# A fused macaron block: another order of the attention's second products, of its partial sums and of its row-maximum units

## The chip, the cores and the metric

One core of a Trainium2 chip runs the whole kernel. The metric is the device time of one execution in microseconds (us). It was measured three times: 918.79, 920.57 and 920.89, median 920.57.

## The reference

The input `x` is 16 sequences of 512 tokens with 128 features, float32. With `ln` a layer norm without weights:

```python
x = x + 0.5 * ffn(ln(x))      # ffn(z) = z @ int4(kernel) + bias + (z @ a) @ b
x = x + attn(ln(x))           # 16 heads of 64, causal
x = x + 0.5 * ffn(ln(x))      # the same weights again
```

The attention computes queries from `Wq`, and keys and values from a latent of 32 features (`Wkv_down`, then `Wk_up` and `Wv_up`), a causal softmax over 512 keys, and the projection `Wout`.

## The kernel before

The weights of keys and values are folded into those of the queries and of the output, so each head works in the 32 latent features. A score is a product with the keys as weights and 123 rows, in which a high and a low part of the queries, the causal mask and the negated row maximum are stacked. It comes out with keys on the partitions and queries on the free axis, and its exponential needs no further subtraction.

The work is a software pipeline over the 16 sequences, written out by hand for five engines (PE is TensorE, DVE VectorE, ACT ScalarE, POOL GpSimd, SP SyncE, which issues the DMAs). `rounds` runs `one_round(t)` for t from -2 to 16. Round t holds the attention of sequence t (`attend`), the row maxima of sequence t+1 (`top`), the first feed-forward part and the queries and keys of t+2 (`prep`) and the output projection and second feed-forward part of t-1 (`end`). A full round has all four; round 0 has no `end`, round 14 no `prep`, and round 15 neither `top` nor `prep`.

A round has 16 steps (`STEPS`). Step s = 4g + j is head group g (four heads) against key block j (128 keys); with causality 512, 384, 256 or 128 queries are left. In it

- PE makes the scores (`score`, L741): four products of 512 columns for j = 0, four of 384 for j = 1, two of 512 (two heads each) for j = 2, one of 512 (four heads) for j = 3. Each waits until the exponential two scores back has emptied its bank. ACT takes the exponential (`exp`, L592) into `first_probs` (j = 0, two buffers) or `later_probs` (one buffer for each other j).
- POOL zeroes what lies above the diagonal (`affine_select`, L515, "select s") and counts `p_ready`.
- PE multiplies the latents with the tile (`weigh_latents`, L754, called W and the step here), with weights of 32 columns, four heads side by side, into `y_bank`. It counts `pv_done`.
- POOL adds `later_probs` of j = 1 and j = 2 onto `first_probs` of the group (`add_probs`, L482), in halves of two heads (`part` 0 and 1). The first add of a group waits for `pv_done` of its j = 0; all four must be there before PE sums this tile over the keys.
- That sum, and that of j = 3 by itself, is `weigh_ones` (L771): 32 and 8 products with `group_ones` as weights, 32 columns again, into `den_bank`.

Each engine does its list in order. On PE a step is cut into slots between the scores: score 0, slot 0, score 1, slots 1 and 2, score 2, slots 3 and 4, score 3, slot 5. `A_AT[s]` lists the slots of the max units of step s (41 per round, and one more at step 0): one product of 512 columns, or two of 384 and 128 or 256 and 256, into a ring of three banks (`max_unit`, L808), which DVE reduces (L1038). `WEIGH[j]` lists how many steps back the tiles lie that W takes in a step of that j, `WEIGH_ONES[j]` the same for the ones, `WEIGH_SLOT[j]` the slot of both. The "front" units (`front_at`: steps 0, 1, 4, 5, 8, 9, 11, 13, 14) and the tail (`TAIL_AT`: 7, 10, 12) come at a step's end; the projection (`project_out`, L866) is in step 7 and needs all four results of `scale_y` (L497).

`ADD_AT` holds (j, part, step, at): the add is in steps 4g + step, ahead of POOL's select (`at` 0) or behind it (`at` 1). `SCALE_AT[g]` is the step ahead of whose select POOL scales group g of the sequence before. ACT's `read_y` (L599) copies `y_bank` to `y_sb` in steps 1, 5, 9 and 13, between its exponentials, after the scaling of that group's old content:

```python
def read_y(off, g):
    wait_batch(act, pv_done, t, off, STEPS, TT * (g + 1))
    wait_batch(act, y_normed, t, off - 1, G, g + 1)
```

The statistics for layer norms go through POOL as four small instructions each (`scale_and_bias`, L449 to L454, in steps 2 and 8 behind the select; `first_rstd`, L458 to L463, in step 14 ahead of it), and `x2b` (L541) and `xb` (L532) are larger POOL instructions in steps 10 and 0.

Of the kernel before, what the change touches and what calls it, by code (L numbers as in the profile page):

```python
# [74 lines left out]

A_AT = [[], [0], [0, 3, 4, 5], [2], [0, 1, 2, 2, 4], [0, 4], [1], [2, 5], [1, 1, 2], [0, 2, 4, 5], [0, 2, 3, 5], [], [0, 2, 2, 3], [3, 5], [0, 0, 2, 5], [0, 0, 0, 3]]
assert sum(len(at) for at in A_AT) == A_UNITS - 1 and len(A_AT) == STEPS


FIRST_A_AT = [[], [0], [0, 3, 4, 5], [2], [0, 1, 2, 2, 4], [0, 4], [1], [2, 5], [1, 1, 2], [0, 2, 4, 5], [0, 2, 3, 5], [], [0, 2, 2, 3], [3, 5], [0, 0, 2, 5], [0, 0, 0, 3]]
assert [sum(len(at) for at in table) for table in (A_AT, FIRST_A_AT)] == [A_UNITS - 1] * 2
assert len(FIRST_A_AT) == STEPS


def units_at(t):

    return FIRST_A_AT if t == -1 else A_AT

# [17 lines left out]
MASK_AT = [1, 4, 7, 10]  # L108
TAIL_AT = [7, 10, 12]
LAG = 2  # L110
WEIGH = [[], [3, 2], [2], [2]]
WEIGH_SLOT = [0, 1, 1, 0]
WEIGH_ONES = [[], [2], [6], []]
PARTS = 2
ADD_AT = [(1, 0, 2, 0), (1, 1, 3, 0), (2, 0, 3, 1), (2, 1, 4, 0)]
NORM_AT = [4, 10]
NORM_TILES = [[0, 1], [2, 3], [], []]
FIRST_TILES = [[0], [1], [2], [3]]
SCALE_AT = [4, 5, 6, 6]
LAST_WEIGH = [[], [3, 2], [], [3, 2]]  # L120
LAST_ONES = [[], [2, 5], [], []]
LAST_ADD_AT = [(1, 0, 3), (1, 1, 3), (2, 0, 4), (2, 1, 4)]
WIDE_FROM = GROUP_SCORES
Y_READ = max(lag for r, lags in enumerate(WEIGH) for lag in lags if (r - lag) % TT == TT - 1)
INVERT_AT = [2]
# [5 lines left out]
def macaron_block(nc, x, wq, wkv_down, wk_up, wv_up, wout, ffn_w, ffn_bias, ffn_a, ffn_b, out):  # L131
    ctx = ExitStack()
    with ctx:  # L133
# [256 lines left out]
        def _(pool):  # L390
# [51 lines left out]
            def one_round(t, par):  # L442
# [22 lines left out]
                def close_y(i):  # L465

                    tile = slice(i * P, (i + 1) * P)
                    wait_batch(pool, y_free, t, -1, G, G)
                    wait_batch(pool, den_made, t, -1, G, i + 1)
                    nc.gpsimd.tensor_tensor(y_norm[:, :, tile], y_sb[:, :, tile], y_norm[:, :, tile],  # L470
                                            ALU.mult).then_inc(y_normed, 1)
# [12 lines left out]
                def adds(s, behind):  # L484

                    for j, part, step, at in ADD_AT:
                        if at == behind and (s - step) % TT == 0:
# [5 lines left out]
                def scale_y(g):  # L493
                    wait_batch(pool, den_made, t, -1, G, g + 1)
                    if g == 0:
                        wait_batch(pool, y_free, t, -1, G, G)
                    nc.gpsimd.tensor_tensor(y_norm[:, g, :], y_sb[:, g, :], y_norm[:, g, :], ALU.mult).then_inc(y_normed, 1)  # L497

                for s in range(STEPS):
# [4 lines left out]
                    for g in range(G):  # L504
                        if attend and end and s == SCALE_AT[g]:
                            scale_y(g)
                    if end and not attend and s == SCALE_AT[0]:
                        close_y(0)
# [170 lines left out]
        def _(pe):  # L679
# [41 lines left out]
            def one_round(t, par):  # L721
# [24 lines left out]
                def weigh_latents(off, s):  # L746
                    g, j = divmod(s, TT)
                    wait_batch(pe, p_ready, t, off, STEPS, s + 1)
                    if s == 0:
                        wait_batch(pe, lat_landed, t, off, DMA, DMA)  # L750
                    if j == 0:
                        wait_batch(pe, y_free, t, off, G, g)
                    for e in range(HG):
                        last = nc.tensor.matmul(y_bank[e * LD:(e + 1) * LD, j * P:L], lat[(par + off) % 2][:, j, :],  # L754
                                         probs_of(s)[:, e, 0:L - P * j], start=(j == 0), stop=(j == TT - 1))
                    last.then_inc(pv_done, 1)
# [128 lines left out]
                for s in range(STEPS):  # L885
                    tiles = units_of(t, s) if top else []

                    def weigh_steps(slot):

                        for lag in WEIGH[s % TT] if slot == WEIGH_SLOT[s % TT] else []:  # L890
                            off, back = (0, s - lag) if s >= lag else (-1, s - lag + STEPS)
                            if t + off < B - 1 and (attend if off == 0 else end):
                                weigh_latents(off, back)
                        for lag in WEIGH_ONES[s % TT] if slot == WEIGH_SLOT[s % TT] else []:
                            off, back = (0, s - lag) if s >= lag else (-1, s - lag + STEPS)
# [302 lines left out]
```

## Time and profile before

| | |
|---|---|
| the profiled execution's own time | 918.79 us |
| its span | 916.7 us |
| mean granted TensorE clock | 0.972 |
| PE busy | 852.5 us, 93% |
| weight loads (PEld) busy | 569.3 us, 62% |
| POOL busy | 733.7 us, 80% |
| DVE busy | 645.4 us, 70% |
| ACT busy | 549.5 us, 60% |

Weight loads overlap products. The ends of products are modelled, so a busy PE may be waiting inside a product's bar; the distance from one start to the next tells more. Shares over the span mix the filling and emptying of the pipeline with the steady rounds.

### The profile page before, as it was taken

The numbers are of one execution on the slowest core, as the hardware profiler recorded it, in microseconds if no ns is written. First come the engines' busy times: TensorE is split into PE (matmuls) and PEld (weight loads), VectorE is DVE, ScalarE is ACT, GpSimd is POOL, SyncE is SP. The second block draws the span as 40 slices with busy tenths as digits, with TensorE's granted clock in tenths as the row PEclk, the third lists the DMA queues.
The fourth block names the chain that finished last, engine by engine and source line by source line (L and its number), as shares of the span: only waits on it lengthen the run. The fifth ranks groups of instructions, "written<-read, shape, count | busy, mean of one in ns | idle before, by whom it ended". The sixth has DMA issues, their size and how long they took to land. (4 is left out here: it accounts for less than half of the span.)

```text
span 916.7 us, 21574 instructions
## 1 busy us (share of the span) xinstructions
PE 852.5 (93%) x7710; PEld 569.3 (62%) x7710; DVE 645.4 (70%) x1818; ACT 549.5 (60%) x1113; POOL 733.7 (80%) x834
## 2 busy tenths in 40 slices
PE   5688999999999999999999999999999999999874
PEld 4445666666666666666576666666566666666543
DVE  3397677677778677678768677778767767767544
ACT  4435666657667566757666565756756565646560
POOL 4305789898989989898989989898988989788642
PEclk9788999999999999999999999999999999999995
DMA  4555351524435251523535251533535151430000
GB/s 100 121 122 122 71 126 30 124 55 101 107 82 125 59 115 49 126 68 88 120 82 126 54 117 39 124 85 83 124 71 137 35 117 46 106 79 14 13 24 11
DMA packets 77545, 77.88 MB, mean 85 GB/s; under 512 B 9392, under 2 KB 51136, under 8 KB 77440
## 3 DMA queue, kind: packets, MB, share of 16 engines
q1 hardware_dynamic: 76640, 75.45, 35.5%
q8 instruction: 61, 1.00, 0.5%
q10 hardware_dynamic: 800, 1.07, 0.4%
q14 instruction: 44, 0.36, 0.1%
HBM read 9.90 MB, written 8.39 MB: 20 GB/s over the span
## 5 line engine op out<-in xcount | busy, mean ns | idle before, releaser
L482 POOL TENSOR_TENSOR first_probs<-first_probs,later_probs 128x768 f32<-128x768 f32 x240 | 371.7, 1558 | 23.8 <-PE bank L754 23.8
L592 ACT ACTIVATE later_probs<-bank 128x384 f32<-128x384 f32 (+1 forms) x448 | 230.8, 538 | 152.4 <-PE bank L741 151.3
L741 PE MATMUL bank<-q_stack,keys 123*128 123x512 f32 (+1 forms) x704 | 308.6, 464 | 9.8 <-ACT first_probs L592 8.3
L1038 DVE TENSOR_REDUCE maxima<-bank 128x1 f32<-128x512 f32 (+1 forms) x384 | 255.3, 683 | 65.6 <-PE bank L808 65.3
L808 PE MATMUL bank<-keys,q_stack 122*128 122x512 f32 (+3 forms) x1024 | 254.9, 336 | 11.2 <-DVE maxima L1038 2.8
L808 PEld LDWEIGHTS bank<-keys,q_stack 122*128 122x128 f32 x1024 | 180.6, 192 | 101.7 <-issue 40.7
L592 ACT ACTIVATE first_probs<-bank 128x512 f32<-128x512 f32 x256 | 139.8, 594 | 106.4 <-PE bank L741 102.5
L1038 DVE TENSOR_REDUCE block_max<-bank 128x4 f32<-128x512 f32 x256 | 174.0, 680 | 39.1 <-PE bank L808 38.4
L741 PEld LDWEIGHTS bank<-q_stack,keys 123*128 123x128 f32 x704 | 128.2, 191 | 72.0 <-ACT first_probs L592 33.7
L515 POOL TENSOR_SCALAR_AFFINE_SELECT later_probs<-later_probs 128x512 f32<-128x512 f32 x192 | 125.6, 655 | 54.6 <-ACT later_probs L592 54.6
L754 PE MATMUL bank<-later_probs,lat 128*32 128x384 f32 (+2 forms) x1536 | 110.2, 389 | 0.7 <-POOL later_probs L515 0.7
L771 PEld LDWEIGHTS bank<-first_probs,group_ones 128*32 128x32 f32 x2048 | 58.2, 110 | 40.2 <-issue 35.5
L497 POOL TENSOR_TENSOR y_norm<-y_sb,y_norm 128x512 f32<-128x512 f32 x60 | 77.1, 1297 | 2.3 <-ACT first_probs L592 1.7
L866 PE MATMUL bank<-w_out,y_norm 128*128 128x128 f32 x512 | 63.7, 285 | 8.5 <-POOL y_norm L497 4.8
L771 PE MATMUL bank<-first_probs,group_ones 128*32 128x128 f32 x2048 | 68.0, 273 | 3.8 <-DVE first_probs L1057 3.8
L837 PE MATMUL bank<-xn_t,w_query 128*128 128x512 f32 x128 | 69.2, 627 | 1.3 <-ACT xn_t L639 0.8
L866 PEld LDWEIGHTS bank<-w_out,y_norm 128*128 128x128 f32 x512 | 61.3, 199 | 13.4 <-issue 13.3
L754 PE MATMUL bank<-first_probs,lat 128*32 128x512 f32 x512 | 69.3, 614 | 0.0
L754 PEld LDWEIGHTS bank<-later_probs,lat 128*32 128x32 f32 x1536 | 37.3, 109 | 43.5 <-issue 28.5
L646 ACT ACTIVATE q_high<-bank 128x512 fp32r<-128x512 f32 x64 | 38.3, 599 | 29.8 <-PE bank L837 29.8
L1075 DVE STREAM_SHUFFLE y_norm<-den_inv 128x128 f32<-128x128 f32 x240 | 53.9, 301 | 0.0
L515 POOL TENSOR_SCALAR_AFFINE_SELECT first_probs<-first_probs 128x512 f32<-128x512 f32 x64 | 41.6, 651 | 14.4 <-ACT first_probs L592 14.4
(123 smaller groups left out, 821.5 us busy)
## 6 DMA issues: line engine op xcount, KB each, us to landing
q_stack<-q_high SPq DMA_DIRECT2D x256, 128.0 KB, 2.4
q_stack<-q_low SPq DMA_DIRECT2D x128, 128.0 KB, 2.5
out_dram<-x SPq DMA_DIRECT2D x32, 256.0 KB, 2.5
x_in<-in_L_attn_x_bld_dram SPq DMA_DIRECT2D x16, 256.0 KB, 3.3
x_back<-out_dram SPq DMA_DIRECT2D x16, 256.0 KB, 2.9
keys<-keys_staged SPq DMA_DIRECT2D x15, 192.0 KB, 2.5
keys<-keys_staged SPq DMA_DIRECT2D x30, 96.0 KB, 2.4
lat<-lat_staged SPq DMA_DIRECT2D x16, 64.0 KB, 1.9
```

The costliest lines, as they stand in the source:

```text
L482: nc.gpsimd.tensor_tensor(total, total, later_probs[j - 1][:, heads], ALU.add).then_inc(added, 1)
L497: nc.gpsimd.tensor_tensor(y_norm[:, g, :], y_sb[:, g, :], y_norm[:, g, :], ALU.mult).then_inc(y_normed, 1)
L515: nc.gpsimd.affine_select(out=diag, in_=diag, compare_op=ALU.is_ge, fill=0.0, base=0, pattern=[[0, HG], [1, n]], channel_multiplier=-1).th ...
L592: nc.scalar.activation(probs_of(s)[:, e:e + heads, 0:n], score_bank(t, u)[:, 0:heads * n].rearrange("p (e q) -> p e q", e=heads), ACT.Exp) ...
L741: nc.tensor.matmul(score_bank(t, u)[:, 0:heads * n], keys[par][:, PLAIN_BLOCK[j], :], q_stack[par][:, first:first + heads, j * P:L], start ...
L754: last = nc.tensor.matmul(y_bank[e * LD:(e + 1) * LD, j * P:L], lat[(par + off) % 2][:, j, :], probs_of(s)[:, e, 0:L - P * j], start=(j == ...
L771: last = nc.tensor.matmul(den_bank[e * LD:(e + 1) * LD, 0:P], group_ones[:, g * TT + i, :], probs_of(s)[:, e, (i - j) * P:(i - j + 1) * P] ...
L808: last = nc.tensor.matmul(bank[:, col:col + n], q_stack[1 - par][0:KC, half * HALF + h, j * P:(j + 1) * P], keys[1 - par][0:KC, blocks, :] ...
L837: last = nc.tensor.matmul(bank[:], w, xn_t[:], start=True, stop=True)
L866: last = nc.tensor.matmul(out_tile(t, i), y_norm[:, g, i * P:(i + 1) * P], w_out[:, g, :], start=(g == 0), stop=(g == G - 1))
L1038: nc.vector.tensor_reduce(out, seg, AX.X, ALU.max).then_inc(a_free, 1)
L1075: last = nc.vector.stream_shuffle(y_norm[:, g, i * P:(i + 1) * P], den_inv[:], [g * TT + i] * LD)
```

## The change

Five tables of the schedule get other values. `A_AT` places the 41 max units on other steps and slots, and `FIRST_A_AT`, for round -1, likewise. By `WEIGH` every tile is now multiplied exactly two steps after its scores, where before block 2 was taken three steps after, together with block 3. By `WEIGH_ONES` both sums over the keys are taken in steps 4g + 1: block 3 of two steps back and block 0 of five steps back; before, block 0 came in the step after, six steps back. `WEIGH_SLOT` places them in slot 1, for j = 3 in slot 3. By `ADD_AT` all adds of block 1 are in POOL's step 4g + 2, of block 2 in 4g + 3, one half ahead of the select and one behind. `SCALE_AT` puts three scalings in step 5 and one in step 6. The last sequence's own tables (`LAST_WEIGH` and the others) stay.

```diff
-A_AT = [[], [0], [0, 3, 4, 5], [2], [0, 1, 2, 2, 4], [0, 4], [1], [2, 5], [1, 1, 2], [0, 2, 4, 5], [0, 2, 3, 5], [], [0, 2, 2, 3], [3, 5], [0, 0, 2, 5], [0, 0, 0, 3]]
+A_AT = [[], [0, 1, 1], [0, 2, 2, 3], [2], [3, 4], [0, 0, 1], [5], [1, 3], [1], [0, 1, 4, 5], [0, 0, 1, 2, 3], [5, 5], [0, 1, 3, 4], [1, 4, 5], [0, 2, 4], [1, 2, 3]]
...
-WEIGH = [[], [3, 2], [2], [2]]
-WEIGH_SLOT = [0, 1, 1, 0]
-WEIGH_ONES = [[], [2], [6], []]
+WEIGH = [[2], [2], [2], [2]]
+WEIGH_SLOT = [1, 1, 1, 3]
+WEIGH_ONES = [[], [2, 5], [], []]
 PARTS = 2
-ADD_AT = [(1, 0, 2, 0), (1, 1, 3, 0), (2, 0, 3, 1), (2, 1, 4, 0)]
+ADD_AT = [(1, 0, 2, 0), (1, 1, 2, 1), (2, 0, 3, 0), (2, 1, 3, 1)]
...
-SCALE_AT = [4, 5, 6, 6]
+SCALE_AT = [5, 5, 5, 6]
```

`FIRST_A_AT` changes exactly as `A_AT` does.

## Rows read from the trace of the kernel before

**Rows 1.** Window sums, round 6 and GpSimd's stretch in it: window, us, busy (instructions), clock.
```profile
383.42:435.42 52.00, 50.68 (x479) 34.16 (x478) 38.54 (x112) 33.19 (x70) 46.61 (x51) 1.00 0.39 91
390.65:406.29 15.64, 14.97 (x149) 8.83 (x141) 13.35 (x54) 9.59 (x20) 15.16 (x16) 1.00 0.33 85
```

**Rows 2.** Timeline of PE: start us, us, what; first scores of rounds 1 and 14.
```profile
123.42 0.63 PE L741 MATMUL bank<-q_stack,keys 123*128 123x512 f32 x2
...
799.68 0.63 PE L741 MATMUL bank<-q_stack,keys 123*128 123x512 f32 x2
```

**Rows 3.** Timeline of PE, steps 2 to 4 of round 6.
```profile
389.46 1.07 PE L754 MATMUL bank<-first_probs,lat 128*32 128x512 f32 x8
390.35 1.06 PE L771 MATMUL bank<-first_probs,group_ones 128*32 128x128 f32 x32
391.33 0.50 PE L741 MATMUL bank<-q_stack,keys 123*128 123x512 f32 x1
...
392.43 0.39 PE L741 MATMUL bank<-q_stack,keys 123*128 123x512 f32 x1
392.75 0.85 PE L754 MATMUL bank<-later_probs,lat 128*32 128x384 f32 x8
393.53 0.51 PE L808 MATMUL bank<-keys,q_stack 122*128 122x512 f32 x1
393.87 0.40 PE L741 MATMUL bank<-q_stack,keys 123*128 123x512 f32 x1
```

**Rows 4.** Timelines of POOL, ACT and PE between W0 and the projection, round 6.
```profile
390.65 1.83 POOL L482 TENSOR_TENSOR first_probs<-first_probs,later_probs 128x768 f32<-128x768 f32 x1 [0.44 <-PE bank L754]
...
400.80 0.59 ACT L599 ACTIVATE y_sb<-bank 128x512 f32<-128x512 f32 x1
...
403.81 2.53 POOL L497 TENSOR_TENSOR y_norm<-y_sb,y_norm 128x512 f32<-128x512 f32 x2
...
406.49 3.81 PE L866 MATMUL bank<-w_out,y_norm 128*128 128x128 f32 x32 [0.37 <-POOL y_norm L497]
```

**Rows 5.** Timeline of PE, steps 0 and 1 of round 6.
```profile
383.42 0.63 PE L741 MATMUL bank<-q_stack,keys 123*128 123x512 f32 x2
384.50 0.98 PE L741 MATMUL bank<-q_stack,keys 123*128 123x512 f32 x2 [0.45 <-ACT first_probs L592]
385.32 0.27 PE L785 MATMUL bank<-identity,maxima 128*32 128x128 f32 x1
...
387.56 0.61 PE L741 MATMUL bank<-q_stack,keys 123*128 123x384 f32 x2
```

**Rows 6.** Timeline of PE, steps 10, 13 and 14 of round 6.
```profile
417.28 1.07 PE L754 MATMUL bank<-first_probs,lat 128*32 128x512 f32 x8
...
427.02 0.44 PE L741 MATMUL bank<-q_stack,keys 123*128 123x384 f32 x1
427.30 0.40 PE L808 MATMUL bank<-keys,q_stack 122*128 122x512 f32 x1
427.53 0.34 PE L741 MATMUL bank<-q_stack,keys 123*128 123x384 f32 x1
427.71 0.40 PE L808 MATMUL bank<-keys,q_stack 122*128 122x384 f32 x2
427.95 1.04 PE L839 MATMUL bank<-xn_t,wkv 128*96 128x512 f32 x2
...
429.64 1.06 PE L754 MATMUL bank<-first_probs,lat 128*32 128x512 f32 x8
430.52 1.06 PE L771 MATMUL bank<-first_probs,group_ones 128*32 128x128 f32 x32
```

**Rows 7.** Timeline of POOL: first add of groups 2 and 3, and the instruction behind the last.
```profile
418.47 1.83 POOL L482 TENSOR_TENSOR first_probs<-first_probs,later_probs 128x768 f32<-128x768 f32 x1 [1.00 <-PE bank L754]
...
427.17 0.64 POOL L515 TENSOR_SCALAR_AFFINE_SELECT first_probs<-first_probs 128x512 f32<-128x512 f32 x1
...
431.83 1.83 POOL L482 TENSOR_TENSOR first_probs<-first_probs,later_probs 128x768 f32<-128x768 f32 x1
...
439.09 0.64 POOL L515 TENSOR_SCALAR_AFFINE_SELECT first_probs<-first_probs 128x512 f32<-128x512 f32 x1
```

**Rows 8.** Waits of the whole run, who waited for whom: us in total, times, longest.
```profile
PEld bank L741 <- ACT first_probs L592: 33.7, 88, 1.1
```

More of the change, by code:

```diff
@@ L73, in nth @@
     return DMA // 2, DMA - DMA // 2 * par
-A_AT = [[], [0], [0, 3, 4, 5], [2], [0, 1, 2, 2, 4], [0, 4], [1], [2, 5], [1, 1, 2], [0, 2, 4, 5], [0, 2, 3, 5], [], [0, 2, 2, 3], [3, 5], [0, 0, 2, 5], [0, 0, 0, 3]]
+A_AT = [[], [0, 1, 1], [0, 2, 2, 3], [2], [3, 4], [0, 0, 1], [5], [1, 3], [1], [0, 1, 4, 5], [0, 0, 1, 2, 3], [5, 5], [0, 1, 3, 4], [1, 4, 5], [0, 2, 4], [1, 2, 3]]
 assert sum(len(at) for at in A_AT) == A_UNITS - 1 and len(A_AT) == STEPS
-FIRST_A_AT = [[], [0], [0, 3, 4, 5], [2], [0, 1, 2, 2, 4], [0, 4], [1], [2, 5], [1, 1, 2], [0, 2, 4, 5], [0, 2, 3, 5], [], [0, 2, 2, 3], [3, 5], [0, 0, 2, 5], [0, 0, 0, 3]]
+FIRST_A_AT = [[], [0, 1, 1], [0, 2, 2, 3], [2], [3, 4], [0, 0, 1], [5], [1, 3], [1], [0, 1, 4, 5], [0, 0, 1, 2, 3], [5, 5], [0, 1, 3, 4], [1, 4, 5], [0, 2, 4], [1, 2, 3]]
 assert [sum(len(at) for at in table) for table in (A_AT, FIRST_A_AT)] == [A_UNITS - 1] * 2
```

## The prediction

> **What bounds the kernel now.** I read the window sums first, for one steady round: TensorE 50.68 us busy of 52.00, GpSimd 46.61, VectorE 38.54, ScalarE 33.19, granted clock 1.00 [rows 1]. The reader should see two full engines, not one. Then the timeline, for the period: the first scores of rounds 1 and 14 start at 123.42 and 799.68 us, 13 rounds of 52.02 us [rows 2]. Whatever the change does to a steady round is therefore paid 13 times in full.
>
> I cut the round at two places, from the end of the latents' product of key block 0 of group 0 ("W0", step 2; group 1's is W4, and so on) at 390.35 [rows 3] to the start of the output projection at 406.49 [rows 4], and from there to the next W0.
>
> Part A lasts 16.14 us. GpSimd is busy for 15.16 of the 15.64 us from 390.65 to 406.29 [rows 1]: its adds begin when W0 is counted done (390.65) and the last `scale_y` ends at 406.34, 0.15 us before the projection starts [rows 4]. Part A is GpSimd's time. Part B lasts 52.00 - 16.14 = 35.86 us. There GpSimd has slack, and TensorE's queue, in its own order, sets the pace, with some waits for ScalarE. At the round's start two first scores and then two more take from 383.42 to 384.50 to 385.32, although the first pair is shown busy for most of it [rows 5]. A 512-column product costs 0.23 us (427.30 to 427.53) and a 384-column score 0.18 (427.53 to 427.71) [rows 6], so the second pair starts 1.08 - 0.46 = 0.6 us late.
>
> **The change, part by part.** No instruction is added or removed on any engine. Only TensorE's and GpSimd's orders change, and through `A_AT` VectorE's a little.
>
> *Array shape.* `weigh_latents` and `weigh_ones` use weights of 32 columns, everything around them 96 or 128. Before, each group has three stretches of such products (steps 4g+2, 4g+3, and 4g+5 for two key blocks with ones); after, it has four, as block 2 moves to step 4g+4. A stretch pays for its borders. A score before one takes 392.43 to 392.75 = 0.32 instead of 0.23. The stretch of 384 columns takes 0.78, where 512 columns followed by more of the same shape take 0.89 (389.46 to 390.35), so 0.67 for its columns and 0.11 to leave. The product behind takes 0.34 instead of 0.23 [rows 3, 6]. Together 0.31 us per stretch, 1.24 per round, of which one (step 4) lies in part A.
>
> TensorEngine Tiling (Array Packing), section Key Properties, of the Trainium skill says that a change of tiling mode, unlike a change of tile, drains the engine. The borders in the rows agree in kind. If a drain were the remainder of a product shown 0.51 long and followed after 0.34, twice a stretch, an estimate by that rule is 0.3 to 0.5 us per stretch, and with 0.5 the four would cost 2.0 instead of 1.24 per round, 10 us more in the run.
>
> *Ones a step earlier.* The ones over the summed first tile (32 products, 390.35 to 391.33 = 0.98, 0.87 without leaving [rows 3]) move from step 4g+6 behind W4g+4 to step 4g+5. For group 3 that is from step 2, in part A, to step 1, in part B: +0.87 in B.
>
> *Max units.* Of the 41, part A holds 14 before and 12 after; B gets two more at 0.24 (427.71 to 427.95, [rows 6]): +0.47.
>
> *Waits that go.* The new stretch of step 0 stands between the second and third score, where 0.6 us were waited: -0.6. In steps 8 and 12 it does the same for about 0.2 each; that is an estimate, from 33.7 us in 88 such waits of the weight loads over the run, 0.4 us each [rows 8], less what is only the load itself. Bounds 0 and 0.4.
>
> *GpSimd.* Second halves of the adds move from steps 3 and 4 to behind the select of steps 2 and 3. The adds' amount per group is the same. `scale_y(0)` moves behind the last add and select 4, all still ahead of `scale_y(3)`: between W0 and the projection stand the same four adds, four selects, four small statistics operations and four scalings. So part A keeps its end, less 0.15 us that select 2 waits for ScalarE behind 0.98 us of ones no longer there. TensorE has 0.87 + 0.47 - 0.31 = 1.0 us less to do in A, and that gain is only a longer wait for GpSimd: A = 16.0. The extra wait of the group 0 ones for their adds lies inside it too.
>
> *The new wait.* The ones over the summed tile need all four adds. Before, GpSimd has four steps for them: from W8's start at 417.28 to the ones at 430.52 are 13.2 us, and the adds are over at 427.17 [rows 6, 7]. After, it has three. I walk through B in five pieces, each taken from the same stretch before plus what moves in or out.
> 1. Projection to W8: 417.28 - 406.49 = 10.79, +0.87 (ones of group 1 now ahead), +0.31, max units 8 and 8, -0.2 = 11.77.
> 2. W8 to the ones of group 2. TensorE would come after 427.02 - 0.11 - 417.28 = 9.63, -0.87, +2 units 0.47, +0.31, -0.2 = 9.34. GpSimd starts its adds 1.19 after W8's start and ends 8.70 later (418.47 to 427.17 [rows 7]), less 0.18 (select 10 no longer waits), plus 0.15 to be seen: 9.86. The later decides: 9.86, a wait of 0.5. Behind it stand all scores of that step.
> 3. From there to W12: 429.64 - 426.91 = 2.73, +0.87, one unit less: 3.36.
> 4. W12 to the ones of group 3. TensorE: 387.56 + 52.00 - 0.11 - 429.64 = 9.81 [rows 5, 6], -0.87, +0.24, +0.31, -0.6 = 8.89. GpSimd: adds begin 2.19 after W12's start, behind the statistics of `first_rstd`, and last 431.83 to 439.09 = 7.26, plus 0.15 = 9.60: a wait of 0.7. That these statistics are no earlier I take from select 13, ahead of them, which follows the last exponential of step 13, now behind the ones.
> 5. To W0's end: 390.35 - 387.45 = 2.90, +0.87 = 3.77.
>
> Sum 38.36 against 35.86: +2.50. With A at -0.15 a steady round costs +2.35 us. Uncertain are the two new waits (0 to 1.2 together, if GpSimd's chain starts a microsecond earlier than before; 2 if it starts one later) and the vanishing ones (0.6 to 1.4).
>
> The other rounds: 0 and 14 lack the tail or the preparation, so GpSimd is light; I take the borders alone, 1.3 each (0 to 2.4). The prologue's max units and the last round, which keeps its own tables, I take at 0 (-1 to +1; nothing in the rows moves there but the place of the scalings).
>
> 13 x 2.35 + 2.6 = 33.2. From the profiled execution's own 918.8: 952.0. The median of the runs before stands 1.8 above that execution; the predicted median is 953. DMA I cost at nothing: keys and queries land before their use in both orders, with the same issues.
>
> The page Trainium Kernel Development and Optimization, section Performance Expectations, of the Trainium skill warns that matmul busy time is a bad metric since matmuls are pipelined. The 0.6 us of waiting inside "busy" agrees [rows 5]. By that rule TensorE has more to regain than the 1.3 us it shows idle, which is the third rival.
>
> **The rivals.**
> - *Borders only.* GpSimd keeps up and the two new waits are nil: -1.2 per round, so 1.15 x 13 + 2.6 = 17.6, median 938. For it: GpSimd has 52.00 - 46.61 = 5.4 us free per round. Against: those lie ahead of the adds, not among them.
> - *ScalarE's knot.* `read_y` of group 0 in step 5 reuses what `scale_y(0)` read. It runs at 400.80 [rows 4]; the scaling would now end near 402.0, one add and one select later, with the last exponential of step 5 queued behind `read_y`, then select 5 and the later scalings. TensorE arrives there about 0.7 later than before, so I cost it at 0. If it bites it lengthens A by up to 1 us: +13, median 966.
> - *Faster.* The stretches fill waits for ScalarE. Over the run the loads of scores wait 33.7 us for the first tiles' exponentials alone [rows 8], 2.1 per round; borders of 1.24 would leave -0.9 per round, median 909. It decides by one point, whether the projection starts clearly less than 15.9 us after W0. Against: GpSimd's 15.16 busy of 15.64 [rows 1], unchanged in amount, and B's own +0.87 and +0.47.
> - *Nothing.* All borders lie under waits and the adds are in time: about 920.
>
> **How the numbers follow.** My forecast (945 to 960) 0.5, borders only (932 to 945) 0.22, the knot or larger waits for GpSimd (960 to 972) 0.17, faster 0.07, nothing 0.04. Within 0.3% (2.8 us, about what a measurement of this kernel can tell from no change) I put 0.04, faster 0.07, slower 0.89. The range, to hold it 8 times in 10: 934 to 966.
>
> The clock I leave at full speed: it is 1.00 in this round, and the waits that come are shorter than the 1.08 us pair already there [rows 1, 5].
>
> **What would show it.** A period near 54.3 us between first scores of rounds. Sixteen stretches of 32-column products per round instead of twelve, about 0.3 us each at the borders. The ones of groups 2 and 3 held up by GpSimd's `first_probs` add, 0.5 and 0.7 us. The projection still 0.15 us behind the last scaling, and 16.0 us after W0. No 0.6 us wait in step 0. I am wrong if the projection comes earlier, if the ones never wait for GpSimd, or if the period is at or under 52.

## The result and the profile after

Before the change the kernel takes 919.68 us (median of 4 runs, 916.20 to 920.89), after it 953.07 us (median of 4, 951.41 to 955.14). The ratio is 1.038, with a 95% interval of 1.035 to 1.040: slower by 33 us. The profiled execution of after took 955.86 us, of which the span is 953.8; that of before 918.79, with a span of 916.7.

The busy times of the page of after (busy us, share of the span, instructions), and the windows of round 6 and of GpSimd's stretch in it:

```profile
PE 867.4 (91%) x7710; PEld 563.8 (59%) x7710; DVE 662.9 (70%) x1818; ACT 546.8 (57%) x1113; POOL 730.2 (77%) x834
...
399.74:453.90 54.16, 51.56 (x480) 33.74 (x476) 39.82 (x112) 33.00 (x70) 46.45 (x51) 1.00 0.38 88
408.81:424.23 15.42, 13.54 (x118) 7.48 (x118) 12.23 (x52) 9.52 (x20) 15.08 (x17) 1.00 0.25 67
```

The columns are those of [rows 1]. A round lasts 54.16 us where it lasted 52.00. GpSimd's and ScalarE's work in it is the same (46.45 against 46.61, 33.00 against 33.19), the clock is full in both. TensorE is shown 0.9 us busier, VectorE 1.3 (0.9 of it one copy that waits while it counts as busy; last section). No instruction was added: the 2.16 us are time in which the engines wait for one another, and what the borders of the new stretches cost TensorE, which its busy time does not tell apart.

Between the two spans lie 37.1 us. By the first scores of the rounds (before at 74.87, 123.42, 799.68 and 847.04; after at 79.35, 128.79, 833.43 and 883.27) they are: prologue +4.5, round 0 +0.9, rounds 1 to 13 together +28.4 (2.18 each), round 14 +2.5, and +0.9 behind it.

The timeline of PE of after, round 6 (start us, us, what, and in brackets the idle time ahead of it and who ended it):

```profile
399.74 0.73 PE L741 MATMUL bank<-q_stack,keys 123*128 123x512 f32 x2
400.40 0.64 PE L754 MATMUL bank<-later_probs,lat 128*32 128x256 f32 x8
400.97 0.98 PE L741 MATMUL bank<-q_stack,keys 123*128 123x512 f32 x2
401.79 0.28 PE L785 MATMUL bank<-identity,maxima 128*32 128x128 f32 x1
...
403.80 0.40 PE L771 MATMUL bank<-later_probs,group_ones 128*32 128x128 f32 x8
404.71 1.08 PE L771 MATMUL bank<-first_probs,group_ones 128*32 128x128 f32 x32 [0.51 <-POOL first_probs L482]
...
407.64 1.07 PE L754 MATMUL bank<-first_probs,lat 128*32 128x512 f32 x8
...
418.19 1.08 PE L771 MATMUL bank<-first_probs,group_ones 128*32 128x128 f32 x32 [0.19 <-POOL first_probs L482]
...
424.43 3.81 PE L866 MATMUL bank<-w_out,y_norm 128*128 128x128 f32 x32 [0.32 <-POOL y_norm L497]
...
436.13 1.07 PE L754 MATMUL bank<-first_probs,lat 128*32 128x512 f32 x8
...
445.53 0.40 PE L771 MATMUL bank<-later_probs,group_ones 128*32 128x128 f32 x8
445.90 1.08 PE L771 MATMUL bank<-first_probs,group_ones 128*32 128x128 f32 x32
...
449.29 1.07 PE L754 MATMUL bank<-first_probs,lat 128*32 128x512 f32 x8
```

The first four rows answer to [rows 5]. The second pair of scores starts 1.23 us after the first instead of 1.08, but 0.57 of it (400.40 to 400.97) is now the new stretch of latents' products; of the 0.6 us that were waited, 0.2 are left. The row at 404.71 is group 3's ones, held up by GpSimd; without the wait they would follow the eight before them, as at 445.90, 0.37 after their start. They follow after 0.91, so 0.5 us go to the wait alone, and 0.72 if counted, as the prediction counts, from when TensorE would have reached them (9.61 us from W12's start to the ones, against its 8.89). At 445.90 (group 2's ones) no wait is shown: GpSimd's add ends within 0.2 us of TensorE's coming. The row at 418.19 is group 0's ones, in part A; they too wait for GpSimd's adds, 0.19 us.

The timeline of POOL of after, which answers to [rows 7]:

```profile
437.31 1.83 POOL L482 TENSOR_TENSOR first_probs<-first_probs,later_probs 128x768 f32<-128x768 f32 x1 [1.43 <-PE bank L754]
...
445.80 0.64 POOL L515 TENSOR_SCALAR_AFFINE_SELECT first_probs<-first_probs 128x512 f32<-128x512 f32 x1
...
451.55 1.83 POOL L482 TENSOR_TENSOR first_probs<-first_probs,later_probs 128x768 f32<-128x768 f32 x1
...
458.81 0.63 POOL L515 TENSOR_SCALAR_AFFINE_SELECT first_probs<-first_probs 128x512 f32<-128x512 f32 x1
```

Group 2's adds begin 1.18 us after W8 and last 8.49, group 3's begin 2.26 after W12 and last 7.26. The ones start 0.10 and 0.09 after they end (445.90; and 458.90, the next round's row of the one at 404.71).

The waits of the whole run, after (who waited for whom: us in total, times, longest); the second row answers to [rows 8]:

```profile
PE bank L771 <- POOL first_probs L482: 11.2, 31, 0.6
...
PEld bank L741 <- ACT first_probs L592: 55.2, 120, 1.0
```

The first row has no counterpart before: its 31 waits are those of group 3's and group 0's ones, one each in most rounds. The second grew, from 33.7 us in 88 waits: the change filled part of the wait in step 0 and made others. A weight load's wait costs TensorE nothing while products ahead of it still run, so this row bears a sign, not a price.

### The profile page after: what moved, and what is told of

It reads as the page before. It is cut to its first block and busy times, and to the rows that moved or that the text cites. A ratio compares the mean times of both kernels' runs of the same rounds, so it can differ in the third digit from the quotient of the medians.

```text
span 953.8 us, 21574 instructions
## 1 busy us (share of the span) xinstructions
PE 867.4 (91%) x7710; PEld 563.8 (59%) x7710; DVE 662.9 (70%) x1818; ACT 546.8 (57%) x1113; POOL 730.2 (77%) x834
## 5 line engine op out<-in xcount | busy, mean ns | idle before, releaser
L741 PE MATMUL bank<-q_stack,keys 123*128 123x512 f32 (+1 forms) x704 | 304.8, 463 | 14.2 <-ACT first_probs L592 12.3
L1038 DVE TENSOR_REDUCE maxima<-bank 128x1 f32<-128x512 f32 (+1 forms) x384 | 259.1, 683 | 83.3 <-PE bank L808 81.8
L808 PE MATMUL bank<-keys,q_stack 122*128 122x512 f32 (+3 forms) x1024 | 246.4, 331 | 14.6 <-DVE maxima L1038 8.9
L808 PEld LDWEIGHTS bank<-keys,q_stack 122*128 122x128 f32 x1024 | 184.3, 194 | 91.9 <-DVE maxima L1038 47.4
L741 PEld LDWEIGHTS bank<-q_stack,keys 123*128 123x128 f32 x704 | 126.0, 190 | 124.5 <-ACT first_probs L592 55.2
L754 PE MATMUL bank<-later_probs,lat 128*32 128x384 f32 (+2 forms) x1536 | 122.5, 393 | 1.3 <-POOL later_probs L515 1.3
L771 PE MATMUL bank<-first_probs,group_ones 128*32 128x128 f32 x2048 | 70.5, 279 | 15.2 <-POOL first_probs L482 11.2
L771 PEld LDWEIGHTS bank<-first_probs,group_ones 128*32 128x32 f32 x2048 | 54.6, 111 | 27.6 <-POOL first_probs L482 22.8
L754 PEld LDWEIGHTS bank<-later_probs,lat 128*32 128x32 f32 x1536 | 31.1, 108 | 47.0 <-issue 26.4
```

The costliest lines, as they stand in the source:

```text
L741: nc.tensor.matmul(score_bank(t, u)[:, 0:heads * n], keys[par][:, PLAIN_BLOCK[j], :], q_stack[par][:, first:first + heads, j * P:L], start ...
L771: last = nc.tensor.matmul(den_bank[e * LD:(e + 1) * LD, 0:P], group_ones[:, g * TT + i, :], probs_of(s)[:, e, (i - j) * P:(i - j + 1) * P] ...
L808: last = nc.tensor.matmul(bank[:, col:col + n], q_stack[1 - par][0:KC, half * HALF + h, j * P:(j + 1) * P], keys[1 - par][0:KC, blocks, :] ...
L1038: nc.vector.tensor_reduce(out, seg, AX.X, ALU.max).then_inc(a_free, 1)
```

## The experiments

All times are medians beside runs of the kernel before on the same chip (917.8 to 919.0). "Period" is that of round 6, A and B its two parts as the prediction cuts them.

**The split alone.** Kernel before, with block 2's product a step earlier:

```diff
-WEIGH = [[], [3, 2], [2], [2]]
-WEIGH_SLOT = [0, 1, 1, 0]
+WEIGH = [[2], [2], [2], [2]]
+WEIGH_SLOT = [1, 1, 1, 0]
```

> The kernel before with only the latents' products split into four stretches per group (WEIGH all two steps back, slots 1, 1, 1, 0). Theory (borders of 0.31 us, partly paid by waits for ScalarE that they fill): part B gains 3 x 0.31 and loses 0.6 us of waiting in step 0 and about 0.2 each in steps 8 and 12, part A stays GpSimd's 16.1 us, so the period stays at 51.9 to 52.2 and the time at 918 to 923. Rival (a full drain at each change of shape, 0.5 us per stretch, nothing filled): period 54.0, time 946.

Measured: 918.0 us, ratio 0.999 (0.9975 to 1.0004), period 52.04, A 16.14, B 35.90. Net, the four new stretches cost nothing. From the projection to W8, with the stretch of step 8, it is 10.95 us (10.79 before), from W8 to W12, with that of step 12, 12.47 (12.36), from W12 to W0's end, with that of step 0, 12.48 (12.71), and A, with that of step 4, is the same. So step 0 gives back about what steps 8 and 12 cost. The rival's four drains of half a microsecond in a round, with nothing filled, would have shown as some 26 us.

**The ones late again.** Kernel after, with the ones of the summed tile in their old step:

```diff
-WEIGH_ONES = [[], [2, 5], [], []]
+WEIGH_ONES = [[], [2], [6], []]
```

> The changed kernel with the ones over the summed tile back in step 4g+6 (WEIGH_ONES as before); adds, scalings, splits and max units as changed. Theory (the earlier ones cost 0.87 us moved into part B and the waits for GpSimd's adds, 0.2 and 0.7 us): the period falls from 54.18 to 52.3 to 52.6 and the time to 928 to 932. Rival (the max-unit table against VectorE, or the borders, are the cost): period stays above 53.5, time above 944.

Measured: 941.3 us, ratio 1.025 (1.022 to 1.028), period 53.3, B 36.27, A 17.03. B lost 2.0 us, about as expected; A grew by 1.1, which was not, so that the period misses its range (52.3 to 52.6). The rounds differ: of rounds 1 to 13 six have an A of 17.0 and seven one of 17.2 to 17.3, and their mean period is 53.45. The timelines of PE, ACT and POOL of this kernel, in A:

```profile
414.47 1.06 PE L754 MATMUL bank<-first_probs,lat 128*32 128x512 f32 x8 [1.20 <-ACT y_sb L599]
...
413.72 0.60 ACT L599 ACTIVATE y_sb<-bank 128x512 f32<-128x512 f32 x1 [1.20 <-POOL y_norm L497]
...
412.34 3.77 POOL L497 TENSOR_TENSOR y_norm<-y_sb,y_norm 128x512 f32<-128x512 f32 x3
```

This is the knot of the rivals: W4 waits for ScalarE's `read_y`, which waits for the first of GpSimd's scalings, which `SCALE_AT` moved back. In the kernel after, TensorE comes to W4 later and does not meet it. Here it shows in the six rounds with the shorter A alone; in the seven others no wait of W4 for `read_y` is shown.

**The prologue's max units alone.** Kernel before, `FIRST_A_AT` replaced by the new table.

> The kernel before with only FIRST_A_AT changed, the max units of round -1. The traces show the first score of round 0 at 74.87 before and 79.35 after. Theory (the new order bunches max units against VectorE in that round): +3 to +4.5 us, time 923 to 925, periods unchanged at 52.0. Rival (start-up and clock differ from execution to execution): within 1.5 us of the kernel before.

Measured: 920.2 us, ratio 1.0023 (1.0008 to 1.0038). The period stays 52.0; round 0's first score is at 77.86. In the profiled executions that have the old table it is at 74.87 to 77.70 (7 of them, before among them), in those with the new at 77.86 to 79.87 (7). The means of the two groups are 76.9 and 79.0, so about 2 us of the 4.5 go with the table and the rest is what one execution differs from another; the median time rose by 1.2 us only. By the time the rival held (within 1.5 us of the kernel before), not the theory (+3 to +4.5).

**Both tables of max units alone.** Kernel before, `A_AT` and `FIRST_A_AT` replaced.

> The kernel before with both max-unit tables changed and nothing else. Theory (two more units in part B, 0.47 us, and the prologue's 4 us): period 52.3 to 52.7, time 928 to 933. Rival (units bunched against VectorE's reductions carry the loss): period 54 or more, time 950. Rival (they fill waits): period 52.0, time 924.

Measured: 965.3 us, ratio 1.052 (1.049 to 1.056), far outside what the theory said; of the rivals it is the one with a period of 54 or more whose numbers fit. This one part alone, in the old order of ones and adds, is slower than the whole change; periods vary from 54.7 to 57.1. B is 38.05 to 38.13 in nearly every round, and what varies is A, 16.6 to 18.8 (17.8 in round 6). Of the 2.2 us in B 1.4 lie between W12 and W0's end. The timelines of PE, DVE and POOL in step 0 of its round 3:

```profile
242.95 0.63 PE L741 MATMUL bank<-q_stack,keys 123*128 123x512 f32 x2
244.08 0.98 PE L741 MATMUL bank<-q_stack,keys 123*128 123x512 f32 x2 [0.50 <-ACT first_probs L592]
245.84 0.27 PE L785 MATMUL bank<-identity,maxima 128*32 128x128 f32 x1 [0.79 <-DVE maxima L1044]
...
244.55 0.18 DVE L1043 TENSOR_REDUCE maxima<-block_max 128x8 f32<-128x24 f32 x1
244.64 1.05 DVE L1044 COPY maxima<-block_max 128x8 f32<-128x8 f32 x1
...
244.39 2.51 POOL L482 TENSOR_TENSOR first_probs<-first_probs,later_probs 128x512 f32<-128x512 f32 x2
```

The step 0 wait stays (0.50), and behind it the transpose of the maxima waits 0.79 for a VectorE copy that takes six times its usual time (see the last section). Over the whole run (waits of PE; who waited for whom: us in total, times, longest):

```profile
PE bank L741 <- ACT first_probs L592: 39.7, 76, 1.5
PE bank L785 <- DVE maxima L1044: 9.6, 13, 0.8
```

Before, the first of these was 8.3 us in 19 waits, and the second did not exist. TensorE's waits for the ring of max units, on VectorE's reductions, did not grow (4.4 us, 4.7 before). So the loss shows as scores that wait for ScalarE's exponentials and as that copy; the reason which the rival gave for its numbers, units bunched against the reductions, is not what the waits show.

**Ones and adds alone.** Kernel before, with

```diff
-WEIGH_ONES = [[], [2], [6], []]
-ADD_AT = [(1, 0, 2, 0), (1, 1, 3, 0), (2, 0, 3, 1), (2, 1, 4, 0)]
+WEIGH_ONES = [[], [2, 5], [], []]
+ADD_AT = [(1, 0, 2, 0), (1, 1, 2, 1), (2, 0, 3, 0), (2, 1, 3, 1)]
```

> The kernel before with only ADD_AT and WEIGH_ONES changed: sums over the keys a step earlier, adds earlier; old splits, scalings and max units. By the account in pieces, part B would be 10.79+0.87, 9.86 and 9.60 from W8 and W12 to their ones (set by GpSimd), 2.73+0.87 and 3.77 = 38.5 us instead of 35.87, part A 16.0: period 54.3 to 54.6, time 947 to 953, as slow as the whole change, since max units and borders then lie under the waits for GpSimd. Rival (each part costs by itself, this one 0.87 and 0.9): period 53.7 or less, time 942 or less. Rival (the max-unit table carries the loss): period 52.5 or less, time under 927.

Measured: 958.6 us, ratio 1.045 (1.043 to 1.046), period 54.75, A 15.96, B 38.79. The pieces of B are 11.63, 9.76, 3.64, 9.96 and 3.80. Four of them are within 0.1 of what was expected; from W12 to group 3's ones it is 0.36 more. Period and time lie above the expected 54.3 to 54.6 and 947 to 953. Its timeline of PE:

```profile
447.31 1.08 PE L771 MATMUL bank<-first_probs,group_ones 128*32 128x128 f32 x32 [0.23 <-POOL first_probs L482]
...
457.52 0.99 PE L741 MATMUL bank<-q_stack,keys 123*128 123x512 f32 x2 [0.45 <-ACT first_probs L592]
458.75 0.27 PE L785 MATMUL bank<-identity,maxima 128*32 128x128 f32 x1 [0.23 <-DVE maxima L1044]
```

Group 2's ones wait for GpSimd; group 3's do not (at 460.91; GpSimd's last add ends at 460.4), because TensorE still loses its time in step 0, which nothing fills here. This part alone costs somewhat more than the whole change. So does the table of the experiment before, so neither run by itself says whose the loss is; the account in pieces does, which fits this kernel and the kernel after, and not that one.

**The change with the old max units.** Kernel after, both tables as before.

> The changed kernel with both max-unit tables as before. Theory (GpSimd's waits set W8 and W12 to ones, so two units less in part B give little): period 53.6 to 54.3, time 944 to 955. Rival (the units table costs what it costs alone, 2.7 us per round and more in e4): period about 51.5, time under 920.

Measured: 962.3 us, ratio 1.048 (1.046 to 1.050), period 54.79, A 16.28, B 38.52. Missed, by the theory (53.6 to 54.3) and by the rival (51.5): the new tables, which cost 2.7 us per round and more on the kernel before, give 0.6 back inside the change.

**Ones late and the scaling early.** The kernel of the second experiment with `SCALE_AT = [4, 5, 6, 6]`.

> The changed kernel with ones late (as e2) and SCALE_AT as before. In e2 the product W4 waits 1.65 us for ScalarE's y_sb copy, which waits for scale_y(0), and part A is 17.0 instead of 15.9. Theory (ScalarE's knot): with scale_y(0) in step 4 again part A returns to 16.0 and the period falls from 53.4 to 52.3 to 52.6, time 926 to 931. Rival (part A is long there for another reason, the max units or the statistics): period stays at 53.2 or more, time 939 or more.

Measured: 937.7 us, ratio 1.022 (1.020 to 1.023), A 16.57, B 36.22; the period is 52.79 in six of rounds 1 to 13 and 53.5 to 53.6 in seven, with a mean of 53.21. In the six, round 6 among them, A fell from 17.03 by 0.46, not by the whole 1.1: W4 still waits 0.57 for `read_y` (1.20 before). In the seven A is 17.3, as in the seven of the second experiment, and W4 shows no such wait. Its timelines of PE and POOL, round 6, the second with another late step:

```profile
411.94 1.06 PE L754 MATMUL bank<-first_probs,lat 128*32 128x512 f32 x8 [0.57 <-ACT y_sb L599]
...
402.36 0.64 POOL L515 TENSOR_SCALAR_AFFINE_SELECT later_probs<-later_probs 128x512 f32<-128x512 f32 x1 [0.64 <-ACT later_probs L592]
```

Select 2 waits 0.64 for the exponential of a score that stands, on TensorE, behind ones and two max units. The knot is real, but the scaling back in its step is worth 0.24 us in the mean of the rounds, about a fifth of what A grew by; by its time this kernel lies between the theory (926 to 931) and the rival (939 or more), nearer the rival. That select is a candidate for the rest, not tested.

**Step 0 alone.** Kernel before, with one product moved into step 0 and nothing else:

```diff
+def weigh_lags(s):
+    return [2] if s < 2 else WEIGH[s % TT]
...
-                        for lag in WEIGH[s % TT] if slot == WEIGH_SLOT[s % TT] else []:
+                        for lag in weigh_lags(s) if slot == (WEIGH_SLOT[s % TT] if s else 1) else []:
```

> The kernel before with one stretch split instead of four: block 2's product of group 3 alone is taken in step 0, slot 1, between the two pairs of first scores. Theory: 0.6 us of waiting for the exponential there is filled for one border of 0.31: period 51.6 to 51.8, time 3 to 5 us under the kernel before. Rival (the freed time returns as another wait, for GpSimd's or ScalarE's turn, as in the full split of e1, which ended at 52.04): no change, within 1 us.

Measured: 914.4 us (9 runs, 912.5 to 916.2), ratio 0.9962 (0.9949 to 0.9975), period 51.73, B 35.61. As expected, and faster than both kernels. The timeline of PE of its round 6 (its lines are numbered 4 higher):

```profile
384.85 0.63 PE L745 MATMUL bank<-q_stack,keys 123*128 123x512 f32 x2
385.41 0.64 PE L758 MATMUL bank<-later_probs,lat 128*32 128x256 f32 x8
385.98 0.94 PE L745 MATMUL bank<-q_stack,keys 123*128 123x512 f32 x2
...
387.23 0.42 PE L745 MATMUL bank<-q_stack,keys 123*128 123x384 f32 x1
387.49 0.40 PE L812 MATMUL bank<-keys,q_stack 122*128 122x512 f32 x1
...
388.04 0.43 PE L758 MATMUL bank<-later_probs,lat 128*32 128x128 f32 x8
```

The second pair starts 1.13 us after the first (1.08 before), with 0.57 us of products in between that step 1 no longer has.

**Shorter adds.** Kernel after, with the adds of groups 2 and 3 over 128 columns.

> The changed kernel, but GpSimd's adds of head groups 2 and 3 cover only 128 of their 384 or 256 columns, so part of the softmax sums is left out; groups 0 and 1 as changed, so part A is untouched. Theory (GpSimd's adds hold up the ones of groups 2 and 3 by 0.2 and 0.7 us, and TensorE would come 9.6 and 8.9 us after W8's and W12's start): both waits vanish, period 53.2 to 53.4, time 939 to 943. Rival (the ones come when they come, the loss is TensorE's own order): period stays within 0.2 of 54.18, time above 950.

Measured: 941.4 us, ratio 1.025 (1.023 to 1.027), period 53.22, A 15.89. The timeline of PE (its lines are numbered 1 higher), W12 and group 3's ones:

```profile
444.00 1.06 PE L755 MATMUL bank<-first_probs,lat 128*32 128x512 f32 x8
...
452.99 1.06 PE L772 MATMUL bank<-first_probs,group_ones 128*32 128x128 f32 x32
```

From W8 to the ones 9.61, 0.16 less than in the kernel after; from W12 to the ones 8.99 here and 8.87 or 8.88 in the other rounds, 0.62 to 0.73 less: as expected. GpSimd's lateness in B is worth 0.94 us a round, what TensorE regains when the adds are never late.

**Shorter scalings.** Kernel after, with `scale_y` over 128 of 512 columns.

> The changed kernel, but each scale_y covers 128 of 512 columns, so three quarters of the normalisation is left out and GpSimd has about 3.7 us less to do between W0 and the projection. As the prediction put it (part A is GpSimd's serial time) part A falls by 3 us or more, period 51.2, time 914. Rival (TensorE arrives only 0.3 us before the last scaling, held up in part A by ScalarE's normalised tiles and by the adds of group 0): part A falls by 0.3 to 0.5 only, period 53.7 to 53.9, time 946 to 949.

Measured: 945.1 us, ratio 1.029 (1.027 to 1.031), period 53.78, A 15.50, B 38.28. The timelines of POOL and PE:

```profile
420.30 0.63 POOL L515 TENSOR_SCALAR_AFFINE_SELECT later_probs<-later_probs 128x512 f32<-128x512 f32 x1 [1.23 <-ACT later_probs L592]
420.90 0.46 POOL L497 TENSOR_TENSOR y_norm<-y_sb,y_norm 128x128 f32<-128x128 f32 x1
...
422.34 0.85 PE L754 MATMUL bank<-later_probs,lat 128*32 128x384 f32 x8
423.13 1.05 PE L866 MATMUL bank<-w_out,y_norm 128*128 128x128 f32 x7
```

The last scaling ends at 421.36 and the projection starts at 423.13 with no wait: 3.3 us less GpSimd work gave TensorE 0.4. The rival was right, and 0.9 us better than its range: GpSimd and TensorE end A nearly together, and GpSimd itself waits there for ScalarE (1.23). All four scalings stand behind group 0's ones, though, so this tests the end of A alone. From W0's start to those ones it is 10.53 us, as in the kernel after (10.55), and they wait 0.20 for GpSimd's adds; from them to the projection 5.86 instead of 6.24.

**One and two max units moved,** on the kernel of step 0 alone. The first: `A_AT[1] = []`, `A_AT[2] = [0, 3, 3, 4, 5]`. The second also: `A_AT[4] = [0, 1, 2, 4]`, `A_AT[5] = [0, 2, 4]`.

> The kernel of e8 with the one max unit of step 1 moved behind W0 in step 2 (A_AT[1] empty, A_AT[2] = [0, 3, 3, 4, 5]), so from part B, where TensorE sets the pace, to part A, where it waits for GpSimd before the projection. Theory: -0.24 us per round, period 51.5, time 3 us under e8's 914.4. Rival (VectorE, busy nearly without a gap in part A, then holds up units and the projection): period 51.7 or more.

> As e11, and one unit of step 4's five moved to step 5, to loosen the bunch against VectorE. Theory (the bunch lies under the wait for ScalarE's normalised tiles and costs nothing): as e11, period 51.5. Rival (bunching in step 4 is what the moved unit runs into): 0.1 to 0.3 us per round better than e11.

Measured: 915.4 (ratio 0.9963, 0.9948 to 0.9978) and 916.6 us (0.9981, 0.9970 to 0.9992), periods 51.73 to 51.76 in both: nothing, where the theory had 51.5 (the medians, 1.0 and 2.2 us above the 914.4 of step 0 alone, don't show a gain either). The timelines of PE and PEld, first of the two, step 1:

```profile
386.55 0.87 PE L745 MATMUL bank<-q_stack,keys 123*128 123x384 f32 x2
387.35 0.43 PE L758 MATMUL bank<-later_probs,lat 128*32 128x128 f32 x8
...
386.98 0.19 PEld L745 LDWEIGHTS bank<-q_stack,keys 123*128 123x128 f32 x1 [0.27 <-ACT first_probs L596]
```

Two scores take 0.80 us here up to the next product; with a max unit between them they took 0.81 (387.23 to 388.04 in the timeline of the kernel above). The unit had stood in a wait for an exponential, so taking it away left the wait: the weight load of the second score waits 0.27 for ScalarE, 0.15 with the unit in its place.

## Why the prediction was right and wrong

*Right.* The direction, and the mechanism in B: the ones a step earlier, and behind them the wait for GpSimd's adds. Per round 2.35 us were predicted and 2.18 measured. The five pieces of B were put at 11.77, 9.86, 3.36, 9.60 and 3.77; after has 11.70, 9.77, 3.39, 9.61 and 3.79. B is 38.26 (38.36 predicted), A 15.90 (16.0). GpSimd is the engine that group 3's ones wait for, with 0.6 to 0.7 us, and the shorter adds show that this lateness, with group 2's, is 0.94 us a round. The ones themselves, back in their old step, give B its other microsecond (2.0 in all of the 2.4 that B grew by). The rivals "borders only", "faster" and "nothing" fall with the wait of 0.51 us for GpSimd ahead of those ones and with the ones-and-adds kernel.

*Array shape.* The sum had 1.24 us for borders and -1.0 for waits that go, +0.24 net; the split alone measured +0.04. By its pieces the stretch of step 8 was put at +0.11 and measured +0.16, step 12 +0.11 and +0.11, step 0 -0.29 and -0.23 (-0.27 of a whole round where it stands alone), and step 4, whose +0.31 the working had under GpSimd's time, nothing. Border and filled wait were not measured apart in any of them.

The Trainium skill, TensorEngine Tiling (Array Packing), Key Properties, has a change of tiling mode drain the engine. The prediction's upper estimate under that rule, 0.5 us a stretch, would have put 2.0 instead of 1.24 on the four stretches, 0.8 more a round; this case's runs (52.04 against 52.00) don't show it where the stretches stand in waits.

*Group 2's wait, mis-sized.* Piece 2 of B had TensorE coming at 9.34 and a wait of 0.5. With the adds shortened TensorE comes at 9.61, so the wait is 0.16. The term that failed is the -0.87 for the ones that leave this piece. With them behind W8 (the ones late again) W8's start and the next latents' product are 3.22 us apart, without them (the shorter adds) 2.67: they gave 0.55. The 0.2 that the stretch of step 12 was to fill was there, by the split alone. The piece came out right since GpSimd, not TensorE, ended it.

*Part A is not GpSimd's time alone.* The prediction read GpSimd's 15.16 busy of 15.64 as the bound, and took everything else in A for slack of 1.0 us. The shortened scalings gave 0.4. They test only what lies behind group 0's ones; up to those ones, the first 9.7 of A's 15.9 us, GpSimd's adds are still what TensorE waits for last (0.19 us at 418.19). TensorE has waits of its own in A, for ScalarE and for the ring of max units, of which the third was there before (0.30) and the first two were not:

```profile
410.50 0.49 PE L808 MATMUL bank<-keys,q_stack 122*128 122x512 f32 x1 [0.37 <-DVE maxima L1038]
...
414.79 0.49 PE L741 MATMUL bank<-q_stack,keys 123*128 123x512 f32 x1 [0.83 <-ACT first_probs L592]
415.65 0.63 PE L830 MATMUL bank<-identity,xn 128*128 128x128 f32 x4 [0.37 <-ACT xn L607]
```

(The timeline of PE of after, in A.) The length came out right because two engines were close together there, and the working saw one of them.

*ScalarE's knot.* Put at 0 in the change because TensorE would be later there. It is 0 there, and it bites as described once TensorE is earlier: with the ones late W4 waits 1.20 for `read_y` in some rounds. But A is longer there by 1.1 us or more in every round, also where that wait is not shown, and the scaling back in its step took away 0.46 in some rounds and nothing in the others, 0.24 in the mean. The rest of A's growth is not the knot's, as far as shown.

*Max units priced by count, mis-sized.* The sum had 0.24 us for each unit, wherever it stood. The two more in B disappeared in pieces that GpSimd ended, so that the tables entered it with -0.24 net (the one less in piece 3). The runs, stacked up from before: 52.00, with ones and adds 54.75, with split and scaling too 54.79, and with the tables 54.16. So the tables are worth -0.6 when they come last, while on the kernel before they cost 2.7 and more, and two units moved by one step gave 0.0. A unit's price depends on whether it stands in a wait and on what it delays; 0.24 us is only its width. Everything but the tables was priced low: without the -0.24 the prediction had 54.6 for the kernel that measured 54.79. So the tables were off by 0.4 and the rest by 0.2 the other way, and the two errors partly cancel in the period, which is luck.

*Edges.* The prologue was put at 0 and is +4.5 between the two profiled executions, of which about 2 go with the table. Round 0 is +0.9 and round 14 +2.5 (1.3 each put); the last round +0.9 (0 put). Together 8.8 instead of 2.6. Against that stand 13 x 0.17 = 2.2 us too many in the rounds. The spans differ by 37.1, the medians by 33.4, the prediction had 33.2: part of the nearness of the median, 953.07 against 953, is luck: the executions profiled stand on opposite sides of their medians.

*Open.* Why the late-ones kernels alternate between two periods, and the kernel with the tables alone among several; in all of them it is A that varies. What brings TensorE from group 0's ones to the projection in A, if not GpSimd: the waits above are seen, none was taken away by itself. Why the tables cost so much in the old order and gain in the new one. Where the ones-and-adds kernel loses its 0.36 us from W12 to the ones is nearly answered by one of its rounds: at the start of round 9 the copy that holds up the transpose of the maxima took 0.19 us instead of 1.14, the transpose came 0.4 us earlier, and the ones started 0.1 us behind GpSimd's last add, 9.83 after W12 instead of about 10.0. By that one round it is the copy which makes TensorE the later of the two in the others.

## What to carry to other kernels

In a schedule like this one, in which several engines run in order and nearly full, move one instruction at a time into a wait that the timeline shows as the distance between starts (the idle time shows only part of it): that was the one move here that gained (0.4%), while the whole change, of which no part added an instruction, cost 3.8%. A result needed a step earlier needs its producer a step earlier too; count from the first event that lets the producer start, on its own queue, and not from the producer's share of busy time. And a table of placements has no price of its own: the same table cost 2.7 us a round and more in one order and gave 0.6 in another, so test parts in the order in which they will run.

## What the hardware showed

A VectorE copy of 128x8 floats takes 0.17 us at its other place in a round, but 1.06 to 1.08 in step 0 of most rounds of the kernel after. The timelines of DVE and POOL of after:

```profile
400.46 0.18 DVE L1043 TENSOR_REDUCE maxima<-block_max 128x8 f32<-128x24 f32 x1
400.56 1.06 DVE L1044 COPY maxima<-block_max 128x8 f32<-128x8 f32 x1
...
399.76 1.83 POOL L482 TENSOR_TENSOR first_probs<-first_probs,later_probs 128x768 f32<-128x768 f32 x1
```

The copy begins while a GpSimd add runs (399.76 to 401.59) and ends 0.03 us after that add; the reduction ahead of it, with as large a result and also beside the add, takes its usual 0.18. The Trainium skill, SBUF — State Buffer, section Who interferes with whom, has copies in the two-port mode and GpSimd's instructions exclude each other for a whole instruction, whoever comes second waiting, and reductions never. This trace agrees in all three: the copy waits, the wait ends with the add, the reduction does not wait. In the kernel after it cost TensorE nothing (the transpose at 401.79 stands behind scores). In the kernel with the tables alone the same copy held TensorE up by 0.79 us in its round 3, and by 9.6 us in 13 waits of the run.
